# P V ahead of the scores in each step of a causal attention on 8 cores

### What does this kernel compute?

```python
logits = jnp.einsum('bhtd,bhds->bhts', q, k) * scale
weights = softmax(logits + causal_mask, axis=-1)
out = jnp.einsum('bhts,bhsd->bhtd', weights, v)
out = out.transpose(0, 2, 1, 3).reshape(b, t, h * dh)
return out @ Wo + bo
```

### What was edited?

In each step the P V of tile n-3 is issued ahead of the scores of tile n. Nothing else differs: the lags, the waits, the buffers and the other engines' programs are the same.

```diff
             for n in range(P.ntl + TLAG):
+                if LAG <= n < P.ntl + LAG:
+                    p_v(n - LAG)
                 if n < P.ntl:
                     scores(n)
-                if LAG <= n < P.ntl + LAG:
-                    p_v(n - LAG)
                 if s_next < P.ngrp - 1 and n == P.lastt[s_next] + TLAG:
                     out_tr(s_next)
                     s_next += 1
```

### Where does the old version spend its time?

How to read it: one execution, slowest core, us unless ns; L and a number is a source line. 1 busy time by engine, 2 the same in 40 slices (tenths; PEclk the granted TensorE clock), 3 DMA queues, 4 the chain that set the end, 5 groups by cost and what they waited for, 6 DMA issues and landing times.

```text
span 3205.0 us, 57749 instructions; the slowest of 8 cores (3039.2 to 3205.0 us)
## 1 busy us (share of the span) xinstructions
PE 2980.9 (93%) x22960; PEld 1790.6 (56%) x23155; DVE 874.9 (27%) x2073; ACT 1135.4 (35%) x1151; POOL 61.3 (2%) x85
## 2 busy tenths in 40 slices
PE   4389999999999999999999989999999999999997
PEld 2134444444454444444478777777777774444443
DVE  3102322222215433311122222222222223333332
ACT  0010101101100222221288888888888880000000
POOL 1000000000000000000000000000000000000000
PEclk9799999999999999999999999999999999999999
DMA  9921322222472332329431112111121132544542
GB/s 158 159 81 40 93 80 60 79 80 53 111 146 60 102 89 61 65 73 257 147 102 55 55 55 94 55 55 55 56 93 56 55 122 83 192 165 143 164 146 91
DMA packets 178435, 311.49 MB, mean 97 GB/s; under 512 B 74435, under 2 KB 150756, under 8 KB 166244
## 3 DMA queue, kind: packets, MB, share of 16 engines
q1 hardware_dynamic: 131540, 237.13, 21.8%
q0 software_dynamic: 46608, 70.39, 14.3%
HBM read 259.91 MB, written 117.96 MB: 118 GB/s over the span
## 4 chain that ended last, share of the span: by engine, by line
PE 73%; ACT 15%; DMA 5%; issue 4%; DVE 2%; ACTq 0%; DVEq 0%; POOL 0%; POOLq 0%; SPq 0%
PE ps L703 25%; ACT mem L1138 15%; PE ps L826 13%; PE ps L695 13%; PE ps L765 6%; PE ps L787 5%; PE ps L822 3%; PE ps L747 3%; DMA mem<-xb 2%; DMA mem<-wk 2%; PE ps L653 2%; DMA mem<-wv 1%; DVE mem L1016 1%; PE ps L796 1%; DMA mem<-xo_scr 0%
## 5 line engine op out<-in xcount | busy, mean ns | idle before, releaser
L1138 ACT ACTIVATE mem<-ps 128x1536 bf16<-128x1536 f32 (+3 forms) x736 | 917.0, 1319 | 141.4 <-PE ps L765 137.5
L703 PE MATMUL ps<-mem 128*128 128x512 bf16 (+1 forms) x4013 | 879.2, 373 | 6.3 <-DVE mem L877 1.9
L703 PEld LDWEIGHTS ps<-mem 128*128 128x128 bf16 x4096 | 395.1, 98 | 424.1 <-issue 6.6
L787 PE MATMUL ps<-mem 128*128 128x129 bf16 x7936 | 576.0, 220 | 14.3 <-DVE mem L1025 13.6
L765 PE MATMUL ps<-mem 128*128 128x256 bf16 (+2 forms) x4096 | 558.0, 270 | 21.8 <-ACT mem L1138 17.9
L787 PEld LDWEIGHTS ps<-mem 128*128 128x128 bf16 x7936 | 505.4, 98 | 60.0 <-issue 22.8
L826 PE MATMUL ps<-mem 128*128 128x512 bf16 x1935 | 445.9, 379 | 2.6
L695 PE MATMUL ps<-mem 128*128 128x512 bf16 x1932 | 433.3, 379 | 2.8
L765 PEld LDWEIGHTS ps<-mem 128*128 128x128 bf16 x4096 | 337.7, 98 | 108.2 <-issue 43.2
L826 PEld LDWEIGHTS ps<-mem 128*128 128x128 bf16 x1984 | 194.2, 98 | 234.1
L695 PEld LDWEIGHTS ps<-mem 128*128 128x128 bf16 x1984 | 191.6, 98 | 220.3
(11 more groups left out here) (63 smaller groups left out, 827.4 us busy)
## 6 DMA issues: line engine op xcount, KB each, us to landing
mem<-xb SPq DMA_DIRECT2D x31, 1024.0 KB, 8.1
out<-mem SPq DMA_DIRECT2D x31, 1024.0 KB, 5.7
mem<-v_scr SPq DMA_DIRECT2D x16, 999.8 KB, 8.1
mem<-xb POOLq DMA_DIRECT2D x31, 512.0 KB, 5.8
mem<-xq POOLq DMA_DIRECT2D x31, 512.0 KB, 5.6
mem<-kt_scr SPq DMA_DIRECT2D x16, 992.0 KB, 5.0
mem<-qu_scr SPq DMA_DIRECT2D x16, 992.0 KB, 10.1
v_scr<-mem SPq DMA_DIRECT2D x28, 516.0 KB, 4.1
```

What stands on the lines that cost most here:

```text
L703: mm = E.matmul(pf[n % 4][:, 0: sub * 128], wblk(R0, i // 4)[:, dc * 512 + (i % 4) * 128: dc * 512 + (i % 4 + 1) * 128], xnt(b)[:, dc * CH ...
L787: mm = E.matmul(o_acc(s, q), ptp(n)[:, c0: c0 + 128], vth(P, h % 2)[:, k * 129:(k + 1) * 129], start=(k == 0 and q == 0), stop=(k == s0 + ...
L1138: E.activation(out=ptp(n)[:, 0:w], in_=scp(n)[:, 0:w], func=AF.Exp, bias=-C_SHIFT, scale=SCALE).then_inc(s_ex, 1)
```

### What were the times without the change?

| | |
|---|---|
| time, median of 3 (lowest to highest) | 3206.42 us (3205.58 to 3211.88) |
| profiled execution, its own time | 3208.06 us |
| span of its slowest core (core 4) | 3205.0 us |
| spans of cores 0 to 3 | 3202.7, 3101.0, 3039.2, 3134.2 us |
| spans of cores 4 to 7 | 3205.0, 3099.5, 3039.6, 3131.9 us |
| mean granted TensorE clock, all cores | 0.987 to 0.992 |
| TensorE busy, of the span | 2980.9 us (93%) |
| ScalarE busy | 1135.4 us (35%) |
| VectorE busy | 874.9 us (27%) |
| core 4, 2100 to 2400 us (attention): TensorE, ScalarE, VectorE busy | 275.06, 257.88, 77.31 us |

### What was expected?

TensorE was taken as the limit, with waits in attention of 69.4 us. Transposes 13 us later, plus 6 us behind evictions, less 3 us of scores' wait, gave +16 us: 3222 us, between 3204 and 3240.

### Did it help?

Run time went up by 2.0%.

The changed kernel is slower: 1.0197 of the time before (a ratio of means), 95% interval 1.0162 to 1.0232. Its four executions have a median of 3273.12 us.

What follows compares the result with a forecast made beforehand.

Steps and rivals of the forecast that it cites:

- Transposes wait for the normalisation, that for a mask, that for an exponential: VectorE normalises a group only after tile l+3's masks, which wait for that tile's exponential: a 3.77 us chain TensorE cannot fill.
- They come later by the length of the last tile's P V: Output transposes of three groups per head: P V of the last tile now precedes the chain; 19 us at most, 13 taken.
- P V behind output evictions waits some 6 us more: Behind one-tile groups, two per head, scores no longer stand between transposes and P V: 0.2 us each, some 6 us.
- The scores' wait for exponentials shrinks by 3 us: TensorE's scores in attention, waiting behind ScalarE's exponentials: this wait may shrink by 3 us.
- Nothing else moves: Rest of the kernel: no change beyond the +16 us sum; the two longest cores have this plan.
- The other side: Transposes really wait for the last tile's P V, gaining 28 us, time about 3178 us; faster was given 0.09.

### Why the forecast had the right side and a quarter of the size

The forecast was 3222 us, slower by 16, with a range to 3240. Measured were 3268, slower by 62 (ratio of means 1.0197, interval 1.0162 to 1.0232). The main cause: a whole P V now stands between output transposes that TensorE has waited for and the scores that give ScalarE work again, three times in a head (47 times on each long core, as no scores follow the last), and the longer waits bring on stretches at half clock. Issuing just those transposes one P V later, so that scores stand right behind them, took the attention of the longest core from 1124.9 to 1069.1 us (1054.9 before the change) and the kernel from 3268.0 to 3219.8 us.

- *Transposes wait for the normalisation, that for a mask, that for an exponential.* Right. With the normalisation ahead of the masks in VectorE's queue, and the changed order on TensorE, the transposes' wait went from 87.2 to 3.7 us, and the kernel took 3169.0 us, less than before the change. The waits that the forecast started from, 69.4 us, are those of a part of the attention; over all of it they were 81.0.
- *They come later by the length of the last tile's P V, 0.40 us in the mean, 19 us at most; taken as 13.* This step failed. The forecast held that a group's last P V, now done ahead of the wait, no longer fills it. The wait grew by 37.7 us, 35 of them in the three groups of a head that the forecast named, by 0.69 to 0.76 us each whether that P V had 12, 3 or 6 blocks. The forecast followed TensorE's order from the scores to the transposes and took TensorE as the pace. In these stretches ScalarE paces: between the sixth group's transposes and the eighth's, it is 12.16 us before and 12.14 after from ScalarE's restart to the next transposes, while from transposes to restart it is 1.14 and 1.83. The 0.69 us between them is the P V of the next step, which is a full tile in all three groups. With the old order (scores ahead of P V) put back in the step of the last tile's P V alone the kernel took 3266.8 us: nothing came back. So the place was right and the reason was not; that these 13 of the forecast's 16 us had the right sign was luck. The profile before held the hint: the scores' own wait for exponentials, 17.9 us in 69 waits over the attention, which the forecast booked as a small gain.
- *P V behind output evictions waits some 6 us more.* About right: 8.8 us, which stayed in every variant of the changed kernel.
- *The scores' wait for exponentials shrinks by 3 us.* It grew by 0.5.
- *Nothing else moves.* This failed too: 23.5 us. In the changed kernel's attention the longest core had 16 stretches of 3.4 us at a granted clock of 0.50 (2 before). With matmuls that nothing reads put into TensorE's waits, and the transposes no earlier, all of them went and the attention fell from 1124.9 to 1101.4 us. The other long core had 7 such stretches with the same program and fell by 11.2 us.
- *The other side: the transposes wait for P V of the last tile, and gain.* Not so: with that P V issued earlier they came later, and taking the mask out of the way ended the wait (3.7 us).

The account of the longest core's 70.0 us in the profiled execution: 23.5 for the half clock (the kernel with filled waits), 32.3 for the P V ahead of the restarting scores (from that kernel's 1101.4 to the 1069.1 with the transposes one P V later, neither with a stretch at half clock), and 14.2 left over. The kernel before had two such stretches itself; without them the left-over would be some 3 us larger, an estimate from 23.5 us for 16. The launch's 62 splits in the same way into 12.4, 35.8 and 13.4: in the median execution the mean granted clock of the two long cores was 0.983 and 0.985, in the profiled one it was 0.980 on the longest. With the normalisation ahead of the masks in both orders the swap costs 15.7 us of attention, and no stretch at half clock is in either: the eviction wait is 8.8 of it, the scores' wait 4.5 and the transposes' 2.0. That is near what is left over; no run takes the left-over apart by itself.

### What carries over to other kernels?

Where two engines feed each other in a loop, the order behind a stall counts: issue first what restarts the other engine, and leave to the stall what it does not need. To size a reordering, take the distance from one stall to the next along both engines and find which of them paces it; the length of the moved piece is a guess until then. And in an in-order queue, work that somebody waits for belongs ahead of work that waits for something later: that alone took the kernel before to 0.984 of its time (0.982 to 0.986).

### What did the runs show of the hardware?

TensorE's granted clock fell to 0.50 behind waits, in attention of which TensorE was busy for about nine tenths. Of the changed kernel's 16 stretches at 0.50 in the attention of the longest core, 11 begin 0.5 to 1.3 us after the start of the eighth group's transposes, which had waited 2.2 to 2.4 us, and the other 5 begin near the start of the tenth group's, from 0.5 us before it to 0.1 us after, TensorE having stood idle there for 1.2 to 1.7 us by then; each of the 5 comes 13.65 us behind another stretch. The two of the kernel before follow waits of 1.63 and 1.45 us of the eighth group. Not every such wait is followed by one, and two long cores with the same waits had 16 and 7; what picks them is open. With the eighth group's waits at 2.0 to 2.2 us (the old order put back in the step of the last tile's P V) each long core had 8; with 1.5 to 1.7 us (the transposes one P V later) neither had any. The Trainium skill ("TensorE: Matmul & The Clock Gate", Part 1: The HAM clock gate) tells of two levels, 1.2 and 2.4 GHz, set by how busy the array has lately been; the trace agrees with 0.50 and 1.00, and with the stretches gone once the waits were filled with matmuls.
